# FFN and cross attention as one program, with attention's buffers over dead FFN buffers

**Profile.** How to read it: one execution, slowest core, us unless ns; L and a number is a source line. 1 busy time by engine, 2 the same in 40 slices (tenths; PEclk the granted TensorE clock), 3 DMA queues, 4 the chain that set the end, 5 groups by cost and what they waited for, 6 DMA issues and landing times. The chain is left out here.

```text
span 1309.1 us, 21895 instructions
## 1 busy us (share of the span) xinstructions
PE 1193.9 (91%) x7114; PEld 939.5 (72%) x7114; DVE 913.8 (70%) x1818; ACT 757.3 (58%) x1768; POOL 615.2 (47%) x604
## 2 busy tenths in 40 slices
PE   3899999999689999567899999999999999999588
PEld 3788888888444444256788888888888888888466
DVE  5678888876579998377666666766666666676285
ACT  3787777765378888355455554555555555554221
POOL 4224888886687775122333333333333433333053
PEclk9999999999889999789999999999999999999989
DMA  6464454532567755313001010010100101000133
GB/s 200 156 232 168 129 159 164 170 109 78 134 146 188 219 156 133 91 54 113 25 11 47 25 56 24 16 40 24 56 24 16 48 16 56 24 17 10 56 133 116
DMA packets 112711, 119.10 MB, mean 91 GB/s; under 512 B 67072, under 2 KB 71168, under 8 KB 112384
## 3 DMA queue, kind: packets, MB, share of 16 engines
q1 hardware_dynamic: 112640, 118.21, 29.5%
HBM read 75.20 MB, written 28.31 MB: 79 GB/s over the span
## 5 line engine op out<-in xcount | busy, mean ns | idle before, releaser
L1875 ACT ACTIVATE pr<-bank,s_nbias,q_scale 128x256 f32<-128x256 f32 x256 | 141.2, 562 | 208.1 <-DVE s_nbias L1708 208.1
L1804 POOL TENSOR_TENSOR pr<-pr,p_rden 128x512 f32<-128x512 f32 x64 | 99.0, 1547 | 192.9 <-DVE p_rden L1712 192.9
L1800 POOL TENSOR_TENSOR q_scale<-q_me,neg_half 128x4 f32<-128x4 f32 x64 | 64.7, 1011 | 123.3 <-DVE q_me L1691 123.3
L1720 DVE TENSOR_TENSOR pT_lo<-bank,pT_hi 128x512 fp32r<-128x512 f32 x128 | 82.2, 683 | 51.4 <-ACT pT_hi L1884 49.8
L1712 DVE RECIPROCAL p_rden<-p_den 128x4 f32<-128x4 f32 x64 | 11.4, 178 | 152.2 <-ACT pr L1875 152.2
L1793 POOL TENSOR_TENSOR q_sq<-q_raw 128x512 f32<-128x512 f32 x64 | 67.1, 1049 | 105.1 <-ACT q_raw L1863 105.1
L438 DVE SCALAR_TENSOR_TENSOR D<-bank,D 128x384 f32<-128x384 f32 x128 | 70.2, 553 | 62.1 <-PE bank L961 53.8
L1936 PE MATMUL bank<-wo_hi,oT_hi 128*128 128x512 f32 x256 | 102.8, 402 | 9.3 <-DVE wo_lo L1657 7.1
L1936 PE MATMUL bank<-wq_hi,a_xT_hi 128*128 128x512 f32 x256 | 106.6, 416 | 1.7 <-DVE a_xT_lo L1676 1.7
L1936 PE MATMUL bank<-wo_hi,oT_lo 128*128 128x512 f32 x256 | 101.9, 398 | 0.0
L1936 PE MATMUL bank<-wo_lo,oT_hi 128*128 128x512 f32 x256 | 101.7, 397 | 0.0
(11 more groups left out here) (287 smaller groups left out, 3711.4 us busy)
## 6 DMA issues: line engine op xcount, KB each, us to landing
w_stage<-in_L_ffn_w SPq DMA_DIRECT2D x48, 512.0 KB, 4.0
w_int_scratch<-w_stage_int SPq DMA_DIRECT2D x24, 256.0 KB, 2.3
x_res<-in_x SPq DMA_DIRECT2D x8, 512.0 KB, 6.2
ctx_in<-in_ctx SPq DMA_DIRECT2D x8, 512.0 KB, 5.7
kT_scratch<-kT_out SPq DMA_DIRECT2D x8, 512.0 KB, 3.5
v_scratch<-v_out SPq DMA_DIRECT2D x8, 512.0 KB, 4.7
planes<-in_L_ffn_pweight SPq DMA_DIRECT2D x16, 256.0 KB, 3.2
planes<-in_L_ffn_nweight SPq DMA_DIRECT2D x16, 256.0 KB, 3.8
```

Of the source, the lines that this page charges most:

```text
L1720: dve.tensor_tensor(pT_lo[:, j, :], psP[j][:], pT_hi[:, j, :].bitcast(F32), ALU.subtract).then_inc(s["p_lo"], 1)
L1800: pool.tensor_tensor(q_scale[:, p, :], q_me[:], core.neg_half[:, 0:GH], ALU.pow).then_inc(s["q_rs"], 1)
L1804: pool.tensor_tensor(pr[:, GH // 2:], pr[:, GH // 2:], rden[:, GH // 2:].unsqueeze(2).to_broadcast([P, GH // 2, S]), ALU.mult).then_inc(s[ ...
L1875: last = act.activation(pr[:, h, :], psS[h // 2][:, (h % 2) * S:(h % 2 + 1) * S], ACT.Exp, bias=nbias[:, h:h + 1], scale=q_scale[:, p, h:h ...
```

**Timings so far.**

| what | value |
|---|---|
| median of three runs | 1312.55 us |
| the profiled execution | 1311.56 us, span 1309.1 us, mean granted clock 0.972 |
| PE busy | 1193.9 us (91%) |
| DVE busy | 913.8 us (70%) |
| ACT busy | 757.3 us (58%) |
| POOL busy | 615.2 us (47%) |
| PE busy in tenths, slices 15 to 19 of 40 (490.9 to 654.6 us) | 9 5 6 7 8 |
| granted clock in tenths, the same slices | 9 7 8 9 9 |

**Computes.**

```python
x = x + jnp.tanh(g_xattn[0]) * _L0_xattn_ref(_layernorm(x), ctx, ctx, ...)   # mLSTM
x = x + jnp.tanh(g_ffn[0])   * _L0_ffn_ref(_layernorm(x), w1, w2, w3)        # quantised gated FFN, 512 -> 2048 -> 512
x = x + jnp.tanh(g_xattn[1]) * _L1_xattn_ref(_layernorm(x), ctx, Wq, Wk, Wv, Wo, q_norm_w, k_norm_w)
x = x + jnp.tanh(g_ffn[1])   * _L1_ffn_ref(_layernorm(x), pweight, nweight, ...)

# _L0_ffn_ref: ternary weights, activations rounded to 8 bits by row
h = jax.nn.silu(bitlinear(x, w1)) * bitlinear(x, w2)
return bitlinear(h, w3)

# _L1_xattn_ref: 16 query heads, 4 key heads, head size 128
q, k = rms_norm(x @ Wq), rms_norm(ctx @ Wk)
probs = jax.nn.softmax(einsum(q, k) / sqrt(128)); return einsum(probs, ctx @ Wv) @ Wo
```

**Modification.** The two stages become two sets of functions that one block calls one after the other, so the barrier, the clearing of semaphores and the release of buffers between them are gone. Attention's buffers are placed by hand from the start of the region that x and the FFN buffers hold, in a new order; waits on semaphores of the FFN stage (`f[...]`) guard those that lie over buffers still in use. The last steps of the FFN stage (those of the last tile on VectorE and TensorE, the last transposes and stores on SyncE) are taken out of its loop and put among the first steps of attention. The diff, without the lines where only the indentation differs, cut to its core:

```diff
 # ffn_stage (phase2 before)
-def phase2(core):
+def ffn_stage(core, ph):
-        @block.sync
-        def _(sp):
+    def sync_part(sp):
-            for n in range(NT + 1):
+        for n in range(NT):
                 row_block(n)
+
+        def last_row_block():
+            row_block(NT)
             sp.wait_ge(s["plane_sum"], NT)
             sp.dma_start(core.wsum_d, wsum[:]).then_inc(s["plane_out"], 16)
             turn_n(NT - 1)
             sp.wait_ge(s["stored"], 16 * NT)
             sp.wait_ge(s["plane_out"], 16)
             sp.wait_ge(s["bias_out"], 16)
-            sp.wait_ge(s["staged"], 16 * (NKV + 2))
+        return last_row_block
...
 # vector_part of the FFN
-            for n in range(NT + 1):
+        for n in range(NT):
                 row_block(n)
-            residual(NT - 1, 1)
+        return product, h_maximum, h_sums, h_scale, h_cast, residual
...
 # tensor_part of the FFN
             down(NT - 2)
-            down(NT - 1)
+        return down
...
-def phase3(core):
+def attention_stage(core, base, limit, f):
+    room = [base]
+    def sb(name, shape, dt=F32):
+        size = -(-4 * math.prod(shape[1:]) // 32) * 32
+        assert room[0] + size <= limit, (name, room[0], size)
+        room[0] += size
+        return nc.alloc_sbuf_tensor_at(name, shape, dt, offset=room[0] - size)
...
 # sync_part of attention
+        sp.wait_ge(f["b_mm"], NSL * NT)
+        sp.wait_ge(f["stored"], 16 * (NT - 2))
             load_x(0, 0)
             load_kv(0)
             load_x(1, 1)
+        last_row_block()
             load_residual(0, 0)
...
 # vector_part of attention
                 if first and k < NKV:
+                if k == 0:
+                    dve.wait_ge(f["plane_out"], 16)
+                    dve.wait_ge(f["bias_out"], 16)
                     w_low(NKV + k)
...
+        product, h_maximum, h_sums, h_scale, h_cast, ffn_residual = ffn
+        product(NT - 1, 3)
+        h_maximum(NT - 1, 1)
+        h_sums(NT - 1, 1)
             norm(0, 0)
+        h_scale(NT - 1, 1)
             normalised(0, 0)
+        h_cast(NT - 1, 1)
+        ffn_residual(NT - 2, 0)
             w_low(0)
             x_low(0)
             w_low(1)
+        dve.wait_ge(f["hT1"], 16 * NT // 2)
             kv_low(0, 0)
-            for g in (2, 3):
-                w_low(g)
+        w_low(2)
             q_stats(0, 0)
+        ffn_residual(NT - 1, 1)
             q_low(0)
+        w_low(3)
             q_stats(1, 1)
             row_max(0, 0)
...
 # scalar_part of attention
                 if first and k < NKV:
+                if k == 0:
+                    act.wait_ge(f["stored"], 16 * NT)
                     w_high(NKV + k)
...
+        act.wait_ge(f["staged"], 16 * (NKV + 2))
+        act.wait_ge(f["b_mm"], NSL * NT)
             w_high(0)
             x_high(0)
             w_high(1)
+        act.wait_ge(f["hT1"], 16 * NT // 2)
             kv_high(0, 0)
-            for g in (2, 3):
-                w_high(g)
+        w_high(2)
             q_copy(0)
             q_high(0)
+        w_high(3)
             q_copy(1)
+        act.wait_ge(f["plane_out"], 16)
             exps(0, 0)
...
 # tensor_part of attention
+        pe.wait_ge(f["sil"], NSL * NT)
+        pe.wait_ge(f["h"], NSL * NT)
             x_turn(0, 0)
             q_project(0, 0, 0)
+        down(NT - 1)
             q_turn(0, 1)
             q_project(1, 0, 1)
             scores(0, 0, 0)
...
+def ffn_and_attention(core, base, limit):
+    with ExitStack() as ph:
+        f, ffn_sync, ffn_vector, ffn_gpsimd, ffn_scalar, ffn_tensor = ffn_stage(core, ph)
+        att_sync, att_vector, att_gpsimd, att_scalar, att_tensor = attention_stage(core, base, limit, f)
+        block = ph.enter_context(core.nc.Block())
+        @block.sync
+        def _(sp):
+            att_sync(sp, ffn_sync(sp))
+        @block.vector
+        def _(dve):
+            att_vector(dve, ffn_vector(dve))
+        @block.gpsimd
+        def _(pool):
+            ffn_gpsimd(pool)
+            att_gpsimd(pool)
+        @block.scalar
+        def _(act):
+            ffn_scalar(act)
+            att_scalar(act)
+        @block.tensor
+        def _(pe):
+            att_tensor(pe, ffn_tensor(pe))
...
 # build
             with core.phase():
-                phase2(core)
-        with core.phase():
-            phase3(core)
+                ffn_and_attention(core, base, SBUF_BYTES)
```

More of the change, by code:

```diff
@@ new lines, in ffn_stage @@
+    hT = sb("f_hT", [P, 2, FC, P], BF16)
+    hmax, hss = sb("f_hmax", [P, 2, 2]), sb("f_hss", [P, 2, NSL])
+    hm, hs, he, r3, rb, m3, rm3, c3 = (
+        sb("f_" + n, [P, 1]) for n in ("hm", "hs", "he", "r3", "rb", "m3", "rm3", "c3"))
+    out_s = sb("f_out_s", [P, 2])
+    planes = sb("planes", [P, 2, 2, PLANE_COLS])
+    halves = sb("plane_halves", [P, PLANE_COLS // NBITS, 2])
+    wsum = sb("plane_sum", [P, EC * E])
+    NUP = 3
+    psA, psB, psO, psX = core.bank[0:3], core.bank[3:6], core.bank[6], core.bank[7]
@@ new lines, in tensor_part, with x_turn, up, down @@
+    def tensor_part(pe):
+        def x_turn(n):
+            pe.wait_ge(s["y"], n + 1)
+            pe.wait_ge(s["x_ev"], n)
+            for c in range(EC):
+                mm = pe.transpose(psX[:, c * P:(c + 1) * P], y[:, c * P:(c + 1) * P], core.ident[:])
+            mm.then_inc(s["x_tr"], 1)
+        def up(n, p, k):
+            i = NSL * n + k
+            if k == 0:
+                pe.wait_ge(s["x_ev"], n + 1)
+            if n == 0 and k > 0:
+                pe.wait_ge(s[f"w_up{k}"], 32)
+            wait_count(pe, s["sil"], i - NUP + 1)
+            for c in range(EC):
+                mm = pe.matmul(psA[i % NUP][:], xqT[:, p, c, :], w_up(0, k)[:, c, :], start=(c == 0), stop=(c == EC - 1))
+            mm.then_inc(s["a_mm"], 1)
+            wait_count(pe, s["h"], i - NUP + 1)
+            for c in range(EC):
+                mm = pe.matmul(psB[i % NUP][:], xqT[:, p, c, :], w_up(1, k)[:, c, :], start=(c == 0), stop=(c == EC - 1))
+            mm.then_inc(s["b_mm"], 1)
+        def down(n):
+            pe.wait_ge(s["res"], n)
+            pe.wait_ge(s[f"hT{n % 2}"], 16 * (n // 2 + 1))
+            for c in range(FC):
+                mm = pe.matmul(psO[:], hT[:, n % 2, c, :], w3T[:, c, :], start=(c == 0), stop=(c == FC - 1))
+            mm.then_inc(s["o_mm"], 1)
+        def body(n, p, down_n, nxt):
+            up(n, p, 0)
+            up(n, p, 1)
+            if nxt is not None:
+                x_turn(nxt)
+            up(n, p, 2)
+            if down_n is not None:
+                down(down_n)
+            up(n, p, 3)
+        x_turn(0)
+        for n in range(NT):
+            if n == 2:
+                pe.wait_ge(s["w_down"], 16 * NSL)
+            body(n, n % 2, n - 2 if n >= 2 else None, n + 1 if n + 1 < NT else None)
+        down(NT - 2)
+        return down
@@ new lines, in attention_stage @@
+    room = [base]
[4 more added lines that the diff above has]
+        return nc.alloc_sbuf_tensor_at(name, shape, dt, offset=room[0] - size)
+    wo_hi = sb("wo_hi", [P, QH, E], F32R)
+    wq_hi, wq_lo = sb("wq_hi", [P, EC, QH * HD], F32R), wq_place(core.pool32_r)
+    x_in = sb("a_x", [P, 2, E])
+    xln = sb("a_xln", [P, E])
+    xT_hi, xT_lo = (sb(n, [P, EC, P], F32R) for n in ("a_xT_hi", "a_xT_lo"))
@@ new lines, in ahead, with sync_part, load_x, load_residual @@
+    def ahead(b, k, d, last):
+        k += d
+        if k < U:
+            return b, k
+        return None if last else (b + 1, k - U)
+    def sync_part(sp, last_row_block):
+        def load_x(n, p):
+            if not (isinstance(n, int) and n < 2):
+                sp.wait_ge(s["xln"], n - 1)
+                fence(sp, s["fence"])
+            sp.dma_start(x_in[:, p, :], core.x_d[bass.ds(n, 1), :, :].rearrange("a p e -> p (a e)")).then_inc(s["x_in"], 16)
+            sp.wait_ge(s["x_in"], 16 * (n + 1))
+            fence(sp, s["fence"])
+        def load_residual(n, p):
+            sp.dma_start(x_out[:, p, :], core.x_d[bass.ds(n, 1), :, :].rearrange("a p e -> p (a e)")).then_inc(s["res_in"], 16)
+            sp.wait_ge(s["res_in"], 16 * (n + 1))
+            fence(sp, s["fence"])
+        def load_kv(b):
+            sp.wait_ge(s["kv_lo"], 2 * NKV * b)
+            fence(sp, s["fence"])
+            sp.dma_start(flat(k_in[:]), core.kT_d[bass.ds(b, 1), :, :].rearrange("a p n -> p (a n)")).then_inc(s["kv_in"], 16)
+            sp.dma_start(v_in[:].rearrange("p t n d -> p (t n d)"), core.v_d[bass.ds(b, 1), :, :].rearrange("a p n -> p (a n)")
+                         ).then_inc(s["kv_in"], 16)
+        def store(n, p):
+            sp.wait_ge(s["y"], n + 1)
+            fence(sp, s["fence"])
+            sp.dma_start(core.x3_d[bass.ds(n, 1), :, :].rearrange("a p e -> p (a e)"), x_out[:, p, :]).then_inc(s["x_out"], 16)
+            sp.wait_ge(s["x_out"], 16 * (n + 1))
+            fence(sp, s["fence"])
+        sp.wait_ge(f["b_mm"], NSL * NT)
+        sp.wait_ge(f["stored"], 16 * (NT - 2))
+        load_x(0, 0)
```

(302 more changed lines are left out.)

1196 lines of the change are left out of this document (467 added, 729 removed).

**Outcome.** Run time went down by 0.96%.

The kernel with the change takes 1300.19 us (median of four runs, 1298.27 to 1300.94) against 1312.28 us before (four runs): a ratio of 0.9904, with a 95% interval of 0.9891 to 0.9918. That is about 12 us faster, with 14.5 us forecast. The profiled executions took 1299.88 us (span 1298.1 us) and 1311.56 us (span 1309.1 us).

What follows compares the result with a forecast made beforehand. Bound where changed by a serial chain through DMA, VectorE and TensorE: Q projection 17.4 us earlier, less 3.7 to 6.2 us, plus about 4 us, gives about 15 us; less 0.5 us for waits, 1298.0 us (1294.5 to 1302.5).

Steps and rivals of the forecast that it cites:

- the first tile's data would be there near 536 us: Attention's first load, needing only the earlier stores: data near 536 us, not 557.4 us, a gross gain of some 21 us.
- the last FFN tile's scale would slip to 537.2 us: VectorE, in order: last tile's scale behind three statistics steps, from 534.62 to about 537.2 us; last transpose near 546.2 us.
- the first Q projection would start near 545.3 us: Start of attention on TensorE, after VectorE's cast, residual and first low weight part: near 545.3 us, 17.4 us earlier.
- the last FFN product would cost 3.7 to 6.2 us: TensorE, behind the first Q projection and before the first transpose of Q: the product costs 3.7 to 6.2 us.
- about 4 us come back: VectorE before Q's low part: weight parts 2 and 3 no longer both stand ahead of it, regaining about 4 us.
- Nothing later gains or loses: After the first transposes of the probabilities: no further change, with 0.5 us taken off for unseen waits.
- The slower end that was named: Attention loads hold SyncE's queue, last transpose and weight halves starve, TensorE's clock stays lower: near 1317 us; slower, chance 0.02.

**Why the prediction was right in its direction and 2.4 us too large in its gain.**

The main cause of the 12 us is the overlap: attention's first load, norm and Q projection run while the last FFN tile waits for its rounding, cast and DMA transpose. With the two stages in one block but no overlap the kernel took 1311.31 us, 0.9999 of the kernel before. With attention's first load issued early as well it took 1309.37 us; with the steps on VectorE and TensorE interleaved too, and the loads of keys, values and the second tile moved ahead, which is the change, 1300.19 us. From the store of the fourteenth tile, the last that attention's first load waits for, to attention's first transposes of probabilities the four kernels need 50.1, 48.2, 45.0 and 38.0 us: 1.9 us went with the barrier, 3.2 us with the early load, 6.9 us with the interleaving and the other loads. These shares hold to about 1 us, as the first Q projection took 4.9 us from its first product to its last in the second and the fourth kernel, and 4.1 to 4.2 us, at a higher clock, in the other two.

The forecast was 1298.0 us (1294.5 to 1302.5), the measured time 1300.19 us. Point by point:

- That the first tile's data would be there near 536 us, some 21 us earlier, held: VectorE took them at 536.76 us, 20.6 us earlier.
- That the last FFN tile's scale would slip to 537.2 us behind the statistics, and its transpose with it, held: 537.89 us, and ScalarE's wait for the transpose ended at 546.72 us, with 546.2 us forecast.
- That the first Q projection would start near 545.3 us held: 545.91 us, 16.8 us earlier (17.4 forecast). That it would itself take longer was not in the sum: 5.29 us at a granted clock of 0.50, the 1.2 GHz level, behind an idle time of 5.72 us; before, the clock rose during it and it took about 4.5 us.
- That the last FFN product would cost 3.7 to 6.2 us behind it came out just under the low end: 3.5 us (551.20 to 554.73 us).
- **The step that was mis-sized is "about 4 us come back"**, since two weight parts on VectorE no longer both stand ahead of Q's low part. Where the forecast looked, 1.7 us came back: the first scores started 15.2 us earlier (573.13 us before, 557.95 us), the transposes of Q just ahead of them 13.5 us (568.18, 554.73 us). But VectorE works out the second unit's Q statistics ahead of the first row maxima, so the first exponentials wait for those too, and this was the longer way. On it 1.2 us came back and 2.5 us were lost: ScalarE's copy of the second Q came 13.5 us earlier (571.67, 558.14 us), GpSimd's square of it 14.7 us (573.55, 558.82 us), the statistics 13.6 us (574.62, 561.03 us), the exponentials (576.93, 564.67 us) and the first transposes of the probabilities 12.3 us. So in place of 4 us gained, 1.2 us were lost. Two things of the change itself caused the loss. The weight part, a subtraction of two arrays in SBUF, that had been ahead of Q's low part now ran beside GpSimd's square of Q, which took 2.18 us; with that weight part moved behind the row maxima the square took 1.04 us and the statistics came 1.1 us sooner. And with a new wait set directly ahead of the first exponentials, the table load that precedes them ran only once their operands were there, so its 1.28 us went onto the path; with the wait one step earlier the load ran in idle time. With both mended the transposes came 2.6 us sooner and the kernel took 1297.47 us, though that time's interval (0.9877 to 0.9910 of the kernel before) overlaps that of the change.
- The forecast came as near as it did partly by luck: 17.4 us, less the product's cost, plus 4 us makes 15 us only with the dear end, 6.2 us, of that cost. With the 3.5 us measured it would have been 17.9 us, so two errors in part cancelled.
- "Nothing later gains or loses" did not hold either, both ways. Of 12.3 us at the first transposes of the probabilities, 10.2 us were left at the fourth (614.87 before, 604.68 us); the first and third units between them ran at a mean granted clock of 0.85 and 0.87, where before they ran at 1.00. From the seventh to the last of the 64 sets the lead grew again, from 10.1 us (654.10, 644.05 us) to 11.2 us (1223.29, 1212.14 us), as most units took 9.66 us where they took 9.69 us before. With the barrier alone gone it grew alike, from 0.1 us to 1.05 us at the 63rd set, so this 1 us comes with the single block or the new buffer places and not with the overlap; why is left open. The spans differ by 11.0 us, the two profiled times by 11.7 us and the medians by 12.1 us, which shows how far such figures carry.
- The slower end that was named, attention's loads holding SyncE's queue so that the last transpose starves, did not come: the transpose was issued at 542.42 us, 0.03 us after the cast ended (541.16 + 1.23 = 542.39 us).

The Trainium skill's page "SBUF — State Buffer", section "SBUF: two separate sides", says that VectorE and GpSimd share a port pair that one instruction holds to its end while the other waits, when VectorE's has two SBUF inputs and GpSimd's reads SBUF. The trace agrees: VectorE's weight part, with two SBUF inputs, ended at 560.10 us, and the square that had started at 558.82 us ended at 561.00 us, 0.90 us later, near its 1.04 us without company. The Trainium skill's page "ScalarE: Activation LUTs", section "What ACT_TABLE_LOAD costs", gives 1.283 us for a table load and 1.38 us for a drain with it. The first agrees (1.28 us); by both the step would be 2.66 us, but the exponentials started 0.02 us behind the load (563.37 + 1.28 = 564.65, 564.67 us), so here the path paid 1.3 us. Where the same kernel loads a table between two activations without idle time, 1.31 us lie between them (353.08 to 354.39 us).

**What to carry to other kernels.**

When one stage drains serially, price the overlap with the next stage and not the barrier between them: here the barrier's 2 us were worth nothing measurable by themselves, and an early load only 2 to 3 us while the consuming engine's order was unchanged. Most of the gain came from putting the next stage's first steps into the waits of the tail on each engine. Then look at what the new order places side by side and where new waits land, above all a wait directly ahead of an activation that needs a new table: those two details took 2.6 us of the 15 forecast.

**What the runs showed of the hardware that was not expected.**

- A table load can wait for the operands of the activation behind it. With a further wait put directly ahead of the first exponentials, the load ran at 563.37 us, behind the operands, its idle time ended by the last of them; with that wait one step earlier it ran right behind the preceding copy of Q (558.20 us, the copy ended at 558.18 us). That the wait listed first stays on the activation and the others go to the load fits both, but is not shown by itself.
- GpSimd's square of 128 x 512 values took 1.04 us alone. Beside a VectorE subtraction of 2.29 us that was already running, it ended 0.90 us after the subtraction did in both cases: in the change it took 2.18 us (subtraction ended 560.10 us, square 561.00 us), in the kernel with the barrier alone gone 2.85 us (568.41 and 569.31 us).
- Time won ahead of a dense stretch can be given back in it: with the barrier gone, attention's first set of probability transposes started 1.9 us earlier, and by the fourth set nothing was left (614.81 and 614.87 us), as the first and the third unit ran at a mean granted clock of 0.83 and 0.87 and not 1.00. Its last unit, at 0.83, took 9.87 us, before, at 1.00, 8.28 us. What decides in which units the clock falls is left open.
